# A third weighing in three passes and masks written by GpSimd, in a layer of attention and a mixture of experts

## The chip, the core and the metric

The kernel runs on one core of a Trainium2 chip. The metric is the device time of one execution in microseconds, as the median of three; lower is better. Engines are named as in the profile: PE is TensorE's matmuls, PEld its weight loads, DVE VectorE, ACT ScalarE, POOL GpSimd, SPq the queue of SyncE, which issues transfers.

## What is computed

One transformer layer over 1024 tokens of 256 features, in float32: attention with 16 query heads of 128 features over 4 key/value heads, with root mean square normalised queries and keys, a soft cap and a causal mask; then a layer norm, a mixture of 2 shared and 32 routed experts (each token takes 6), and a second layer norm.

```python
q = rmsnorm(x @ wq.T, q_gamma); k = rmsnorm(x @ wk.T, k_gamma); v = x @ wv.T    # per head
attn = 50 * tanh((q @ k.T * 128 ** -0.5) / 50)
attn = softmax(where(causal, -inf, attn)) @ v
x = layernorm(x + attn @ wo.T)
shared = mean(relu(x @ sw1 + sb1) @ sw2 + sb2 for 2 experts)
gates = top 6 of softmax(x @ router_w + router_b), renormalised
routed = sum(gates[e] * (relu(x @ rw1[e] + rb1[e]) @ rw2[e] + rb2[e]) for 32 experts)
x = layernorm(x + shared + routed)
```

## The kernel before

**Parts.** Most products are made of parts: an operand is split into a rounded copy (`..._hi`, by ScalarE) and what is left (`..._lo`, by VectorE's subtraction), and a product is three passes: hi by hi, lo by hi, hi by lo (`split3`). A whole product in float32 is one `matmul` call that the trace shows as two records.

**Front.** Keys, the first two query heads and values are projected from `xT`, squares are turned by TensorE, summed (`q_sum`, `q_var`), raised to the power -1/2 by GpSimd (`q_rinv`) and spread back by TensorE (`front_spread`). For the later heads the inverse roots go to memory and back by two transfers (`rinv_all`).

**Heads.** A head is five steps (`HEAD_STEPS`) of key tiles by query columns, up to 1024 columns together. A step's scores (`score`) go to one of two PSUM slots, ScalarE makes `tanh` of them into `capped`, VectorE adds the causal mask where a diagonal block is (`mask`), ScalarE makes `exp` into `prob`, TensorE weighs the values (`weigh`) and VectorE adds the probabilities for the softmax's sum (`add`). Steps 1 and 3 are weighed in parts (`PARTED`): ScalarE copies to `prob_hi`, VectorE subtracts to `prob_lo`, both single buffers; the other steps are weighed whole. TensorE runs `score` three steps ahead of `weigh`; between them (`early`, `late`) it projects the query head after next, turns squares and sums, and projects the output of the head before. VectorE divides and adds that to `res` (`residual`). The last head has steps of its own.

**Order.** Each engine has its own program, written out by hand; each executes in order, and semaphores join them. What moves is therefore the place of a call in one of these lists. SyncE's queue issues all transfers.

**Experts.** After the attention, 46 steps of up projection, relu, gate, split and down projection; the last step is done by halves of the tokens, then all is turned back, normalised and stored.

Of the kernel before, what the change touches and what calls it, by code (L numbers as in the profile page):

```python
# [6 lines left out]
F32R = mybir.dt.float32r  # L7
# [35 lines left out]
STEP_MASKS = (((0, 1, 128), (512, 2, 128)), (), ((0, 2, 256),), (), ((0, 1, 128), (512, 2, 128)))  # L43
# [50 lines left out]
PARTED = (1, 3)  # L94
assert all(kt < HALF for i in PARTED for _, kt, _, _ in HEAD_STEPS[i])

# [28 lines left out]

def is_parted(n):
    return n % NSTEP in PARTED and n < STEPS - NSTEP


def parted(n):  # L130

    n = min(n, STEPS - NSTEP)
    return len(PARTED) * (n // NSTEP) + sum(1 for i in PARTED if i < n % NSTEP)
# [9 lines left out]
def last_add(n):  # L143
    return sum(ADD_COUNTS[:n + 1]) - 1

# [40 lines left out]
def layer(nc, dram):  # L186
    with ExitStack() as ctx:
# [24 lines left out]
        v_hi, v_lo = sb("v_hi", [P, 2, HALF, HD], F32R), sb("v_lo", [P, 2, HALF, HD], F32R)  # L212
# [15 lines left out]
        xT = prob_sum[:].rearrange("p a b c -> p a (b c)")  # L228
# [67 lines left out]
        masked, added = signal("masked"), signal("added")  # L296
# [24 lines left out]
        mixed_raw, mixed_hi, mixed_lo = k_norm[:, 2, 0:512], v_hi[:, 0], v_lo[:, 0]  # L321
# [56 lines left out]
        last_split, last_downed = signal("last_split", NB), signal("last_downed", NB)  # L378
# [21 lines left out]
        downed = signal("downed", 2)  # L400
        y_by_dve, y_by_act = signal("y_by_dve"), signal("y_by_act")
# [5 lines left out]
        def _(sp):  # L407
            sp.dma_start(wkv[0][:, :, 0:HD], dram["wkv"][0][:, :, 0:HD]).then_inc(wk0_in.sem, 16)
            for b in range(NB):
                cols = slice(b * QB, (b + 1) * QB)  # L410
                sp.dma_start(xT[:, :, cols], dram["xT"][:, :, cols]).then_inc(x_in[b].sem, 16)
            sp.dma_start(gammas[:], dram["gammas"]).then_inc(gammas_in.sem, 16)
# [64 lines left out]
            for b in range(NB):  # L477
                tiles = slice(b * HALF, (b + 1) * HALF)
                sp.wait_ge(normed[1][0].sem, normed[1][0].value(0, min((b + 1) * HALF, NORM_ACT[1]) - 1))
                if (b + 1) * HALF > NORM_ACT[1]:  # L480
                    sp.wait_ge(normed[1][1].sem, normed[1][1].value(0, (b + 1) * HALF - NORM_ACT[1] - 1))
# [1262 lines left out]
```

## Time and profile before

| | |
|---|---|
| three runs | 667.72, 668.04, 669.33 us; median 668.04 |
| the profiled execution | 668.57 us; span 666.8 us |
| TensorE's granted clock, mean | 0.997 |
| busy: TensorE, VectorE, ScalarE, GpSimd | 96%, 77%, 60%, 9% of the span |
| bytes read from memory | 27.03 MB |

The span is from the first to the last instruction of the program; the execution's own time is 1.8 us more. Busy times of an engine are the union of its instructions' durations; matmuls overlap each other, so the distance of two starts tells what one costs. The attention part ends near 390 us, the expert part near 655.

### The profile page before, as it was taken

To read this page: it belongs to the slowest core of one execution; us is meant where nothing else is said; L and a number is where in the kernel's file an instruction comes from. 1 tells how busy PE (TensorE), PEld (TensorE's weight loads), DVE (VectorE), ACT (ScalarE), POOL (GpSimd) and SP (SyncE) were. 2 spreads that over 40 slices of the span, in tenths; PEclk is the share of its full clock that TensorE was granted. 3 is DMA by queue.
4 is the path that set the end of the run, shared out by engine and by line. 5 is a ranking of instruction groups with operands and counts; after the bars stand their busy time and mean duration, and the time that the engine had idled before them with its cause. 6 is when DMAs were issued, how large, how long until landed. Compare 5 with 4: busy or idle time off the path is not lost.

```text
span 666.8 us, 9905 instructions
## 1 busy us (share of the span) xinstructions
PE 643.4 (96%) x3188; PEld 521.2 (78%) x3188; DVE 512.5 (77%) x1028; ACT 403.3 (60%) x495; POOL 57.1 (9%) x43
## 2 busy tenths in 40 slices
PE   5999999999999999999999999999999999999994
PEld 2787778888888888888887667888888888888873
DVE  2656799999999999999898986666666666666665
ACT  5568878787788778887776455433333333333333
POOL 0311111101111011110110310000000000000001
PEclk9999999999999999999999999999999999999998
DMA  7001121010210110001120100111111111111101
GB/s 252 32 0 33 33 64 32 2 64 33 63 30 5 64 32 33 13 21 34 32 72 11 33 0 20 52 47 47 47 47 47 47 47 47 47 47 47 47 25 63
DMA packets 24307, 28.59 MB, mean 43 GB/s; under 512 B 6224, under 2 KB 20816, under 8 KB 24272
## 3 DMA queue, kind: packets, MB, share of 16 engines
q1 hardware_dynamic: 24272, 28.14, 14.0%
q8 instruction: 19, 0.31, 0.2%
q14 instruction: 16, 0.13, 0.1%
HBM read 27.03 MB, written 1.11 MB: 42 GB/s over the span
## 4 chain that ended last, share of the span: by engine, by line
PE 85%; DVE 6%; DMA 3%; issue 2%; ACT 2%; POOL 2%; SPq 0%; ACTq 0%; DVEq 0%
PE psum_attn L1283 61%; PE psum_attn L1558 18%; PE psum_attn L1329 4%; DMA rinv_all<-rinv 1%; POOL q_rinv L503 1%; DVE prob_sum L931 1%; DVE res L972 1%; DMA prob_sum<-in_xT 1%; DVE stats L1116 1%; POOL rstd L524 1%; PE psum_attn L1347 1%; DVE prob_lo L850 1%; DVE key_sum L955 0%; DVE q_sum L856 0%; DMA rinv<-q_rinv 0%
## 5 line engine op out<-in xcount | busy, mean ns | idle before, releaser
L790 ACT ACTIVATE capped<-psum_attn,b 128x1024 f32<-128x1024 f32 x44 | 49.1, 1117 | 150.5 <-PE psum_attn L1283 150.5
L1154 DVE TENSOR_TENSOR qT_lo<-prob,qT_hi 128x1024 fp32r<-128x1024 f32 x43 | 52.7, 1226 | 78.0 <-ACT qT_hi L799 78.0
L617 ACT ACTIVATE capped<-psum_attn 128x1024 f32<-128x1024 f32 (+1 forms) x80 | 75.3, 941 | 46.6 <-PE psum_attn L1283 45.9
L1283 PE MATMUL psum_attn<-x_hi,wq_hi 128*128 128x512 f32 x244 | 100.2, 411 | 0.3 <-ACT capped L779 0.3
L1283 PE MATMUL psum_attn<-x_lo,wq_hi 128*128 128x512 f32 x244 | 95.5, 391 | 0.0
L1283 PE MATMUL psum_attn<-x_hi,wq_lo 128*128 128x512 f32 x244 | 95.3, 391 | 0.0
L1283 PE MATMUL psum_attn<-prob,v_all 128*128 128x512 f32 (+3 forms) x264 | 80.7, 438 | 0.0
L637 ACT ACTIVATE prob<-capped 128x1024 f32<-128x1024 f32 (+1 forms) x80 | 77.4, 968 | 3.1 <-DVE capped L915 2.8
L1283 PE MATMUL psum_attn<-qT_hi,kT_hi 128*128 128x512 f32 (+1 forms) x192 | 72.8, 379 | 0.0
L1558 PE MATMUL psum_attn<-qT_hi,wq_hi 128*128 128x512 f32 x180 | 71.4, 397 | 1.2 <-DVE qT_lo L1154 0.6
L1558 PE MATMUL psum_attn<-qT_lo,wq_hi 128*128 128x512 f32 x180 | 71.1, 395 | 0.0
L503 POOL TENSOR_TENSOR q_rinv<-q_var,minus_half 128x8 f32<-128x8 f32 x20 | 45.8, 2291 | 294.9 <-DVE q_var L863 288.9
L1558 PE MATMUL psum_attn<-qT_hi,wq_lo 128*128 128x512 f32 x180 | 70.9, 394 | 0.0
L931 DVE TENSOR_TENSOR prob_sum<-prob_sum,prob 128x512 f32<-128x512 f32 (+3 forms) x129 | 67.3, 522 | 2.8
L1283 PE MATMUL psum_attn<-qT_lo,kT_hi 128*128 128x512 f32 (+1 forms) x192 | 66.5, 347 | 0.0
L1283 PE MATMUL psum_attn<-qT_hi,kT_lo 128*128 128x512 f32 (+1 forms) x192 | 66.4, 346 | 0.0
L972 DVE SCALAR_TENSOR_TENSOR res<-psum_attn,inv_sum,res 128x256 f32<-128x256 f32 x128 | 54.3, 476 | 4.4 <-PE psum_attn L1283 4.2
L1283 PEld LDWEIGHTS psum_attn<-prob,v_all 128*128 128x128 f32 x264 | 42.7, 190 | 18.6 <-issue 16.3
L1283 PEld LDWEIGHTS psum_attn<-x_hi,wq_hi 128*128 128x128 f32 x244 | 45.8, 188 | 13.0 <-DVE res L972 0.8
L1283 PEld LDWEIGHTS psum_attn<-x_hi,wq_lo 128*128 128x128 f32 x244 | 45.9, 188 | 11.2
L1283 PEld LDWEIGHTS psum_attn<-x_lo,wq_hi 128*128 128x128 f32 x244 | 45.8, 188 | 10.0
L1149 DVE TENSOR_TENSOR prob<-capped 128x1024 f32<-128x1024 f32 x43 | 52.4, 1219 | 0.0
(172 smaller groups left out, 1251.1 us busy)
## 6 DMA issues: line engine op xcount, KB each, us to landing
wq_raw<-in_w SPq DMA_DIRECT2D x92, 128.0 KB, 2.1
rinv_all<-rinv SPq DMA_DIRECT2D x14, 512.0 KB, 4.0
wq_raw<-in_wq SPq DMA_DIRECT2D x4, 512.0 KB, 4.1
wo_raw<-in_wo SPq DMA_DIRECT2D x4, 512.0 KB, 4.6
prob_sum<-in_xT SPq DMA_DIRECT2D x2, 512.0 KB, 5.9
res<-in_x SPq DMA_DIRECT2D x1, 1024.0 KB, 10.4
out_x<-v_all SPq DMA_DIRECT2D x2, 512.0 KB, 3.2
capped<-in_wkv SPq DMA_DIRECT2D x1, 512.0 KB, 7.0
```

Source lines behind the costliest of these rows:

```text
L503: nc.gpsimd.tensor_tensor(q_rinv[:], q_var[:], minus_half[:], ALU.pow).then_inc(q_rinv_done.sem, 1)
L524: nc.gpsimd.tensor_tensor(rstd[:, k, tiles], var_eps[:, k, tiles], minus_half[:, tiles], ALU.pow).then_inc(norm_rstd.sem, 1)
L617: nc.scalar.activation(capped[:, n % 3, 0:w], score_ps[n % 2][:, 0:w], ACT.Tanh, scale=SCALE / CAP).then_inc(tanh_done.sem, 1)
L637: nc.scalar.activation(prob[:, n % 3, 0:w], capped[:, n % 3, 0:w], ACT.Exp, scale=CAP).then_inc(exp_done.sem, 1)
L790: nc.scalar.activation(hidden[:, s, :], slot[s], ACT.Relu, bias=bias).then_inc(relu_done.sem, 1)
L931: op = nc.vector.tensor_tensor(to, to, one, ALU.add)
L972: last = nc.vector.scalar_tensor_tensor(out=res[:, i, :], in0=bank[:, k * D:(k + 1) * D], scalar=inv_sum[:, h % 2, i:i + 1], in1=res[:, i, ...
L1149: nc.vector.tensor_tensor(gated[:, s, :], hidden[:, s, :], gatesT[:], ALU.mult).then_inc(gate_done.sem, 1)
L1154: nc.vector.tensor_tensor(h_lo[:, s, :], gated[:, s, :], f32(h_hi[:, s, :]), ALU.subtract).then_inc(h_split.sem, 1)
L1283: mm = nc.tensor.matmul(out, stationary, moving, start=first and j == 0, stop=final and j == len(passes) - 1, skip_group_check=True)
L1329: mm = nc.tensor.transpose(out[:, i * P:(i + 1) * P], rows[:, i * P:(i + 1) * P], ident[:])
L1558: mm = nc.tensor.matmul(yT[d][b], stationary, moving, start=False, stop=False, skip_group_check=True)
```

## The change

1. `PARTED` now has step 4 too, for the columns from 128 on: `{1: 0, 3: 0, 4: 128}`. The step's tiles change places so that the small one (128 columns, key tile 7) comes first and stays whole, and the tiles of 512 and 384 columns are weighed in parts. `v_hi` and `v_lo` hold 6 key tiles in place of 4. Head 14's last step stays whole (`WHOLE_FROM`).
2. GpSimd masks the diagonal blocks by `affine_select` in place in `capped`, in heads 0 to 14, between its inverse roots. VectorE keeps the last head's masks.
3. VectorE's and ScalarE's lists are reordered within a head: adds apart, `sum_keys` and `inverse_sum` apart, halves of `wq_lo` in two steps, `k_lo`, `v_lo` and `q_lo` elsewhere.
4. Start: `xT` is laid out by halves and issued first; Wk's first part and the gammas are issued from ScalarE's queue; seven idle products of `ident` run ahead of the first; sums, spreads and `q_hi` of the front change places.
5. Tail: the last two down projections go half by half, the first half is turned before the second half's products, ScalarE's bias is added by quarters, and the output's second half is stored by two transfers.

```diff
-    ((1, 4, 0, 512), (1, 7, 512, 128), (1, 5, 640, 384)),
+    ((1, 4, 512, 512), (1, 7, 0, 128), (1, 5, 128, 384)),
...
-PARTED = (1, 3)
+PARTED = {1: 0, 3: 0, 4: 128}
+PART_TILES = 1 + max(kt for i, first in PARTED.items() for _, kt, col, _ in HEAD_STEPS[i] if col >= first)
...
+WHOLE_FROM = STEPS - NSTEP - 1
 def is_parted(n):
-    return n % NSTEP in PARTED and n < STEPS - NSTEP
+    return n % NSTEP in PARTED and n < WHOLE_FROM
...
         @block.sync
-            sp.dma_start(wkv[0][:, :, 0:HD], dram["wkv"][0][:, :, 0:HD]).then_inc(wk0_in.sem, 16)
             for b in range(NB):
-                cols = slice(b * QB, (b + 1) * QB)
-                sp.dma_start(xT[:, :, cols], dram["xT"][:, :, cols]).then_inc(x_in[b].sem, 16)
-            sp.dma_start(gammas[:], dram["gammas"]).then_inc(gammas_in.sem, 16)
+                sp.dma_start(xT[:, b], dram["xT"][b]).then_inc(x_in[b].sem, 16)
...
         @block.gpsimd
+            def mask(n):
+                pool.wait_ge(tanh_done.sem, tanh_done.at(n))
+                for first, blocks, stride in masks_of(n):
+                    part = capped[:, n % 3, first:first + blocks * stride].rearrange(
+                        "p (b c) -> p b c", b=blocks)[:, :, 0:P]
+                    last = nc.gpsimd.affine_select(out=part, in_=part, compare_op=ALU.is_ge, fill=MASKED, base=0,
+                                                   pattern=[[0, blocks], [1, P]], channel_multiplier=-1)
+                last.then_inc(masked.sem, 1)
+            for t in range(len(FRONT) - 1):
+                inverse_root(t)
+            mask(0)
+            inverse_root(len(FRONT) - 1)
+            for n in range(STEPS - NSTEP):
+                h, i = divmod(n, NSTEP)
+                if n + 2 < STEPS - NSTEP and masks_of(n + 2):
+                    mask(n + 2)
+                if i == 2 and h + 2 < H:
+                    inverse_root(nth(h + 2))
...
         @block.scalar
+            act.dma_start(wk0, dram["wk0"]).then_inc(wk0_in.sem, 16)
+            act.dma_start(gammas[:], dram["gammas"]).then_inc(gammas_in.sem, 16)
...
-                    if is_parted(n + 1):
+                    if is_parted(n + 1) and i != 3:
                         prob_hi_part(n + 1)
                 if i == (2 if h == H - 1 else 3):
                     o_hi(NB * h)
+                if i == 3 and n + 1 < STEPS and is_parted(n + 1):
+                    prob_hi_part(n + 1)
...
         @block.vector
-            wq_lo_part(0)
+            for c in range(DC):
+                wq_lo_part(0, c)
+            front_variance(0)
             wkv_lo_part(1)
-            front_variance(0)
...
                 if i == 0:
+                    if h >= 1:
+                        add(n - 1, 0)
                     if 2 <= h + 1 < H:
                         normalise(h + 1, 0)
+                    if h >= 1:
+                        add(n - 1, 1)
+                    if h == H - 2:
+                        o_lo(NB * (h - 1) + 1)
+                        prob_lo_part(n + 1)
+                    if 2 <= h + 1 < H:
                         normalise(h + 1, 1)
                     if h >= 1:
-                        add(n - 1)
+                        add(n - 1, 2)
+                    if 1 <= h < H - 2:
                         o_lo(NB * (h - 1) + 1)
-                    mask(n + 2)
-                    add(n)
-                    if is_parted(n + 1):
+                    add(n, 0, 1)
+                    if h < H - 2 and is_parted(n + 1):
                         prob_lo_part(n + 1)
+                    add(n, 2)
...
         @block.tensor
+            for _ in range(7):
+                nc.tensor.matmul(psum[:, 7, 0:P], ident[:], ident[:], start=True, stop=True)
...
-                    if is_parted(n):
+                    if is_parted(n) and col >= PARTED[i]:
                         passes = split3(v_hi[:, g % 2, kt, :], v_lo[:, g % 2, kt, :],
...
-            front_spread(5)
             for n in range(STEPS):
                 if n + 3 < STEPS:
                     score(n + 3)
+                if n == 0:
+                    front_spread(5)
...
+            for d in range(DC):
+                down_ahead(d, 0)
+            down_last(0)
+            down_ahead(0, 1)
+            turn_result(0)
+            down_ahead(1, 1)
+            down_last(1)
+            turn_result(1)
```

VectorE's list from the subtraction for step 3 to the adds of step 4, in one head, before (`prob_lo` is that subtraction, `res` the residual, `oT_lo` the output's split, `key_sum` the softmax's sum):

```order
L850 TENSOR_TENSOR prob_lo<-prob,prob_hi 128x1024
L915 TENSOR_TENSOR capped<-capped,causal 128x128
L915 TENSOR_TENSOR capped<-capped,causal 128x256
L972 SCALAR_TENSOR_TENSOR res<-psum_attn,inv_sum,res 128x256 x4
L949 TENSOR_TENSOR oT_lo<-psum_attn,oT_hi 128x512
L931 TENSOR_TENSOR prob_sum<-prob_sum,prob 128x512 x2
L955 TENSOR_REDUCE key_sum<-psum_attn 128x4
L958 RECIPROCAL inv_sum<-key_sum 128x4
```

The same place after:

```order
L901 TENSOR_TENSOR prob_lo<-prob,prob_hi 128x1024
L1031 SCALAR_TENSOR_TENSOR res<-psum_attn,inv_sum,res 128x256 x4
L987 TENSOR_TENSOR prob_sum<-prob_sum,prob 128x512
L1005 TENSOR_TENSOR oT_lo<-psum_attn,oT_hi 128x512
L901 TENSOR_TENSOR prob_lo<-prob,prob_hi 128x896
L987 TENSOR_TENSOR prob_sum<-prob_sum,prob 128x512
L1011 TENSOR_REDUCE key_sum<-psum_attn 128x4
L1031 SCALAR_TENSOR_TENSOR res<-psum_attn,inv_sum,res 128x256 x2
L1017 RECIPROCAL inv_sum<-key_sum 128x4
```

The masks are gone, and a subtraction of 896 columns stands between the output's split and the second add.

ScalarE's list from the copy for step 3 (`prob_hi`) into the next head, after (`capped` is tanh, `prob<-capped` exp):

```order
L688 ACTIVATE prob_hi<-prob 128x1024
L656 ACTIVATE capped<-psum_attn 128x1024
L678 ACTIVATE prob<-capped 128x1024
L700 ACTIVATE oT_hi<-psum_attn 128x512
L688 ACTIVATE prob_hi<-prob 128x896
L656 ACTIVATE capped<-psum_attn 128x1024
L678 ACTIVATE prob<-capped 128x1024
L656 ACTIVATE capped<-psum_attn 128x512
L678 ACTIVATE prob<-capped 128x1024
L688 ACTIVATE prob_hi<-prob 128x1024
L700 ACTIVATE oT_hi<-psum_attn 128x512
```

Before, the list was the same without the copy of 896 columns.

TensorE's last weighing of a head, after; before it was three whole products (`prob,v_all`) of 512, 128 and 384 columns:

```order
L1365 MATMUL psum_attn<-prob_hi,v_hi 128x512
L1365 MATMUL psum_attn<-prob_hi,v_lo 128x512
L1365 MATMUL psum_attn<-prob_lo,v_hi 128x512
L1365 MATMUL psum_attn<-prob,v_all 128x128
L1365 MATMUL psum_attn<-prob_hi,v_hi 128x384
L1365 MATMUL psum_attn<-prob_hi,v_lo 128x384
L1365 MATMUL psum_attn<-prob_lo,v_hi 128x384
```

## Rows read from the trace of the kernel before

**Rows 1.** The page: busy us, share and instructions of each engine.
```profile
PE 643.4 (96%) x3188; PEld 521.2 (78%) x3188; DVE 512.5 (77%) x1028; ACT 403.3 (60%) x495; POOL 57.1 (9%) x43
```

**Rows 2.** The chain of waits: start us, us, what; one head to the next.
```profile
198.29 9.90 PE psum_attn L1283 x45
...
219.40 9.89 PE psum_attn L1283 x45
```

**Rows 3.** Timeline of TensorE in one head: start us, us, engine, line, op, tiles.
```profile
201.96 0.39 PE L1283 MATMUL psum_attn<-x_hi,wq_hi 128*128 128x512 f32 x1
...
216.67 0.40 PE L1283 MATMUL psum_attn<-prob_hi,v_hi 128*128 128x512 f32 x1
...
217.37 0.28 PE L1283 MATMUL psum_attn<-wo_hi,oT_hi 128*128 128x256 f32 x1
...
219.96 1.89 PE L1283 MATMUL psum_attn<-prob,v_all 128*128 128x512 f32 x6
...
221.91 0.39 PE L1283 MATMUL psum_attn<-qT_hi,kT_lo 128*128 128x512 f32 x1
```

**Rows 4.** Timeline of ScalarE, same head.
```profile
202.16 1.03 ACT L617 ACTIVATE capped<-psum_attn 128x1024 f32<-128x1024 f32 x1 [0.79 <-PE psum_attn L1283]
...
210.74 1.07 ACT L646 ACTIVATE prob_hi<-prob 128x1024 fp32r<-128x1024 f32 x1
```

**Rows 5.** Windows: us, busy us of PE, PEld, DVE, ACT, POOL, clock, DMA.
```profile
180.00:210.00 30.00, 30.00 (x159) 24.32 (x158) 28.25 (x58) 24.94 (x33) 2.54 (x1) 1.00 0.13 37
```

**Rows 6.** Timeline of VectorE, same head.
```profile
199.16 1.66 DVE L972 SCALAR_TENSOR_TENSOR res<-psum_attn,inv_sum,res 128x256 f32<-128x256 f32 x4
...
213.34 1.22 DVE L850 TENSOR_TENSOR prob_lo<-prob,prob_hi 128x1024 fp32r<-128x1024 f32 x1
...
217.57 1.41 DVE L931 TENSOR_TENSOR prob_sum<-prob_sum,prob 128x512 f32<-128x512 f32 x2
...
219.44 0.69 DVE L955 TENSOR_REDUCE key_sum<-psum_attn 128x4 f32<-128x512 f32 x1 [0.47 <-PE psum_attn L1329]
```

**Rows 7.** Groups by line: engine, op, tiles, shapes, count, busy us, mean ns.
```profile
L915 DVE TENSOR_TENSOR capped<-capped,causal 128x256 f32<-128x256 f32 (+1 forms) x80 | 26.7, 366 | 1.6 <-ACT capped L617 1.6
...
L494 POOL TENSOR_SCALAR_AFFINE_SELECT causal<-causal 128x256 f32<-128x256 f32 x1 | 0.4, 408 | 0.0
```

**Rows 8.** Timeline of GpSimd: the first q_rinv and one in a head.
```profile
20.74 1.65 POOL L503 TENSOR_TENSOR q_rinv<-q_var,minus_half 128x8 f32<-128x8 f32 x1 [18.59 <-DVE q_var L863]
...
213.52 2.54 POOL L503 TENSOR_TENSOR q_rinv<-q_var,minus_half 128x8 f32<-128x8 f32 x1 [18.53 <-DVE q_var L863]
```

**Rows 9.** Timeline of the start: the first transfers and TensorE.
```profile
0.75 0.67 SPq L408 DMA_DIRECT2D capped<-in_wkv  x1
...
7.00 5.39 PE L1283 MATMUL psum_attn<-prob_sum,capped 128*128 128x512 f32 x8 [7.00 <-DMA prob_sum<-in_xT]
...
12.23 3.60 PE L1283 MATMUL psum_attn<-prob_sum,wq_raw 128*128 128x512 f32 x8
...
15.66 1.04 PE L1329 MATMUL psum_attn<-ident,q_square 128*128 128x128 f32 x8
```

**Rows 10.** Timeline of TensorE: its waits in the attention part.
```profile
19.90 1.26 PE L1329 MATMUL psum_attn<-ident,prob 128*128 128x128 f32 x8 [0.44 <-DVE q_sum L856]
...
53.55 1.09 PE L1347 MATMUL psum_attn<-ident,q_rinv 128*128 128x128 f32 x8 [1.46 <-POOL q_rinv L503]
...
81.28 0.50 PE L1283 MATMUL psum_attn<-prob_hi,v_hi 128*128 128x512 f32 x1 [0.83 <-DVE prob_lo L850]
...
354.68 0.50 PE L1283 MATMUL psum_attn<-prob_hi,v_hi 128*128 128x512 f32 x1 [1.38 <-DVE prob_lo L850]
```

**Rows 11.** Timeline of the tail.
```profile
656.58 1.42 DVE L1116 BATCH_NORM_STATS2 stats<-psum_attn 128x6 f32<-128x256 f32 x4
...
658.46 1.42 DVE L1116 BATCH_NORM_STATS2 stats<-psum_attn 128x6 f32<-128x256 f32 x4
...
661.91 1.35 SPq L482 DMA_DIRECT2D out_x<-v_all  x2
```

More of the change, by code:

```diff
@@ L144, in last_add, with add_onto @@
     return sum(ADD_COUNTS[:n + 1]) - 1
+def add_onto(n, k):
+    b, (c0, c1) = adds_of(n)[k][:2]
+    for m in range(n, n - NSTEP, -1):
+        for j in reversed(range(k if m == n else ADD_COUNTS[m])):
+            b_there, (d0, d1) = adds_of(m)[j][:2]
+            if b_there == b and d0 < c1 and c0 < d1:
+                return last_add(m) - ADD_COUNTS[m] + 1 + j
 NSTEPS = NWHOLE + NROUTED
@@ L495, in _, with inverse_root @@
                                     pattern=[[0, 2], [1, P]], channel_multiplier=-1).then_inc(mask_made.sem, 1)
[L496 removed]
+            def inverse_root(t):
                 pool.wait_ge(q_var_done.sem, q_var_done.at(t))
@@ L685, in _ @@
             v_copy(2, 5)
-            for b in range(NB):
-                q_hi(1, b)
             v_copy(3, 6)
@@ L690, in _ @@
             leave_front(-3, 7)
+            for b in range(NB):
+                q_hi(1, b)
             leave_front(-2, 8)
@@ L920, in prob_lo_part, with add @@
                 dve.wait_ge(prob_hi_done.sem, prob_hi_done.at(m))
-                lo(prob_lo[:, 0:w], prob[:, n % 3, 0:w], prob_hi[:, 0:w]).then_inc(prob_split.sem, 1)
-            def add(n):
+                first = PARTED[n % NSTEP]
+                lo(prob_lo[:, first:w], prob[:, n % 3, first:w], prob_hi[:, first:w]).then_inc(prob_split.sem, 1)
+            def add(n, *parts):
                 h, i = divmod(n, NSTEP)
                 dve.wait_ge(exp_done.sem, exp_done.at(n))
-                for k, (b, (c0, c1), first, second) in enumerate(adds_of(n)):
+                for k in parts or range(ADD_COUNTS[n]):
+                    b, (c0, c1), first, second = adds_of(n)[k]
                     to = prob_sum[:, h % 2, b, c0:c1]
@@ L1057, in _ @@
                 if i == 2:
-                    mask(n + 2)
-                    add(n)
+                    if h >= 1:
+                        sum_keys(h - 1, 1)
+                    add(n, 0)
                     if h >= 1:
@@ L1300, in project @@
                         pe.wait_ge(x_in[b].sem, x_in[b].at(0))
-                    whole = wq_raw if j == 0 else wkv[0]
-                    passes = [(whole[:, c, w], xT[:, c, cols]) for c in range(DC)]
+                    whole = wq_raw if j == 0 else wk0
+                    passes = [(whole[:, c, 0:HD], xT[:, b, c, :]) for c in range(DC)]
                 else:
```

159 lines of the change are left out of this document (89 added, 70 removed), and 2 rows, old and new, of the table STEP_ADDS.

## The prediction

> **What bounds the kernel now.** I read the engines' totals first: TensorE is busy 643.4 of 666.8 us, VectorE 512.5, ScalarE 403.3 [rows 1]. A busy TensorE may still hide waits, because its matmuls overlap, so the chain of waits came next: through the middle of the attention part it is nothing but matmuls, and it repeats: 198.29 and 219.40 us are the same place in two neighbouring heads, so a head takes 21.11 us [rows 2]. Inside a head I compared starts, not durations: three passes of a weighing in parts run from 216.67 to 217.37, 0.23 us each [rows 3], and in the timeline of the whole head no start is later than its passes make it. So a head costs what its matmuls cost, and only fewer passes there, or waits elsewhere, can move the time. TensorE's timeline gives those: the start, where the first matmul comes at 7.00 us and the first eight are slow [rows 9], 0.44 us on q_sum at 19.90, 1.46 us on q_rinv at 53.55, and twice a late prob_lo, at 81.28 and 354.68 [rows 10]. The expert part after 400 us has no such wait and its loop isn't in the diff; the tail is a chain over four engines [rows 11].
>
> **Part 1: the third weighing in parts.** In the last step of heads 0 to 13 the tiles of 512 and 384 columns go from one whole product to three passes; the tile of 128 stays whole. Before: six records start at 219.96 us, and the second pass of the next group starts at 221.91; less that group's first pass of 0.23 it is 1.72 us [rows 3]. After: 0.70 for 512 columns, 0.70 x 384/512 = 0.52 for 384 (a fixed cost per pass may add 0.05), and for the whole 128 its share of the 1024 columns of before, 1.72/8 = 0.22. Sum 1.44 to 1.49. Saved 0.23 to 0.28, I take 0.27 x 14 = 3.8 us.
>
> It is paid for elsewhere. ScalarE gets a copy of 896 columns: 1.07 x 896/1024 = 0.94 us [rows 4]. VectorE gets a subtraction of 896, 1.22 x 0.875 = 1.07 us [rows 6], and loses the masks, 26.7 us over 80, some 1.6 us a head [rows 7]. The load is no worry (28.25 and 24.94 of 30 us now) [rows 5]; the order is. There is one prob_hi, so the new copy waits for step 3's weighing to end: 217.37, where the next group starts, plus the 0.17 by which a pass outlives its slot: 217.54 [rows 3]. Copy done at 218.5, subtraction at 219.6, and TensorE asks for it at 219.96: 0.35 us to spare. ScalarE is in order: behind the waiting copy stand tanh and exp of the next head's first step (3 us later than now), tanh and exp after them, and a copy, by the copy's row about a microsecond each and half for the short tanh: busy until near 223.2. TensorE asks for that first exp only after the next head's scores and one projection, past 223, and the pause of 0.79 us before the tanh of 202.16 takes up the rest [rows 4]. VectorE behind the new subtraction: one of the two adds of 217.57 (0.70), key_sum (0.69), a reciprocal (0.18) and four residual instructions (1.66), less some 0.08 us of overlap at each of four seams, end at 222.5 [rows 6]. TensorE needs the last of them for the next head's first projection: 201.96 [rows 3] plus a head of 21.11 less 0.27, so 222.8. 0.3 us to spare. In heads 1, 5 and 9 half of wq_lo (0.6 us) stands ahead and TensorE waits 0.25 us more than now: +0.7 us for the three.
>
> **Part 2: masks on GpSimd.** The nearest row is the constants' affine select, 0.41 us for 256 columns, in place of VectorE's masks of 0.37 on average [rows 7]; by it the five are at most 2.0 us a head beside a q_rinv of 2.54, on an engine otherwise free. Each follows its tanh and its exp comes a whole step (some 4 us) later; only the next head's first mask stands behind q_rinv, which ends at 216.1 [rows 8], and its exp moves to 219. Cost 0, if the two engines don't hinder each other. In one way they do: q_rinv takes 1.65 us at 20.74 but 2.54 at 213.52, where prob_lo, running since 213.34, had 1.04 us to go [rows 6, 8]; prob_lo stayed at 1.22. So GpSimd waits for a running VectorE subtraction. Whether VectorE would wait for a running mask no row shows; the bounds are 0 and all of 2.0 us a head. By my walk the masks start near 209.3, 216.1 and 220.6, beside a pause of VectorE and residual instructions that read PSUM, so I take 0.
> The Trainium skill ("SBUF — State Buffer", "Who interferes with whom") says that a VectorE instruction with two SBUF inputs and a GpSimd one that reads SBUF exclude each other, and that the second to come waits for the whole of the first. The trace agrees for GpSimd (the 0.89 us longer q_rinv). By that rule the other half, an add that waits for a mask, happens where the two meet.
>
> **Part 3: the start.** xT is issued first, in the place of the transfer at 0.75 us that takes 0.67 [rows 9], in rows of one piece, and Wk's first part goes over ScalarE's queue. Taken: 1.0 us earlier (0.7 for the issue, 0.3 for the bytes no longer ahead; bounds 0 and 2). The first eight records take 5.23 us (7.00 to 12.23), the next eight of the same width 3.43 (12.23 to 15.66) [rows 9]: the lower and then the upper level of TensorE's clock, 1.8 us lost. Seven idle products of 128 columns from 1.8 us on run some 3 us, to 4.8, and x comes at 6.0. Whether the clock has risen by then, with a pause before it, no row tells. Bounds 0 and 1.8, I take 0.9. q_sum moves ahead of wkv_lo, so the wait at 19.90 goes, 0.6 us with the slot it delays. The spread that waited 1.46 us for q_rinv at 53.55 moves behind a score of 1.4 us; next late is the last normalisation, on which the projection after it waits 0.7: gain 0.7 [rows 10]. Start together: 3.2 us.
>
> **Part 4: two late prob_lo.** TensorE idled 0.83 us before 81.28 and 1.38 before 354.68, with the 0.17 of an outlived slot 1.0 and 1.55 [rows 10]. Both subtractions stood behind normalisations that wait for the rinv transfer, behind adds and a mask. In head 1 the mask (0.33) and two adds (1.0) leave the way: wait gone, 1.0 us. In head 14 a normalisation, adds and the mask go behind it, so it is ready 2 us earlier, but the q_lo for the last head then comes 0.35 us late: gain 1.2.
>
> **Part 5: the tail.** The first half is turned ahead of the second half's products, and its statistics start 1.1 us before 656.58. But the second half's stay near 658.5, since VectorE does the first half's ahead of them [rows 11]. What is left is that the last pieces of the output are smaller; the two transfers are issued from 661.91 to 663.26 and the span ends at 666.8 [rows 11]. Bounds +0.5 and -1.5; I take -0.5.
>
> **Sum.** -3.8 + 0.7 - 3.2 - 1.0 - 1.2 - 0.5 = -9.0 us. The profiled execution took 668.57, 0.53 above the median of 668.04, so 659.0 for a median.
>
> **Rivals.**
> A, the start gives less: the clock rises only with the real products, and x is earlier by its issue alone. For it: no row of a raised clock after a pause; against: the added work is of the kind that raised it. It costs 0.9 + 0.3 to 1.0 of the sum: 660.3.
> B, the third weighing waits: a margin of 0.3 us is used up by a hop or a queue that I didn't count, and every head stands 0.3 us, which is all it gained. For it: weighing, copy, subtraction, weighing is a chain without cover; against: VectorE idles before key_sum at 219.44 today [rows 6]. 14 x 0.3 = 4: 663.
> C, GpSimd's masks hold VectorE up. All five in full are 2.0 us a head, against 1.2 us of VectorE's pauses (1.75 of 30) [rows 5] plus 0.5 saved. Only the mask whose tanh ends at 220.6 meets the tight place: 0.41 less 0.3 there, at worst 0.4 a head: +2 to +5 us, 661 to 664. The skill's rule above gives this where masks meet adds.
> D, slower than before, by ScalarE: the queue behind the copy that waits for step 3 isn't empty when the next head's scores arrive, each head hands its delay on, and the period becomes ScalarE's own. It decides from 9.0/14 = 0.65 us a head; at 1 us a head 673. For it: five instructions behind one wait; against: the pause of 0.79 us right after them [rows 4] and a load of 17.6 (24.94/30 of 21.11) plus 0.9 in 20.8 us.
> E, the change doesn't do what it says: fewer passes, but a pass costs what its weights' loading costs. Starts of 0.23 us for 512 columns speak against it [rows 3]; then no gain in part 1: 662.
>
> **How the numbers follow.** Forecast 0.50 (its own range 656.5 to 661), A 0.16, B 0.14, C 0.12, D 0.05, E 0.03. The range for 8 in 10 takes in A, most of B and C and, below, a clock that is up at once and an earlier x: 655.8 to 664.3. What a measurement can tell from no change is 0.3%, 2 us, so faster means below 666: the forecast, A, E and nearly all of B and C: 0.92; within 0.3% 0.04 (parts of B, C and D), slower 0.04.
>
> **What would show it.** A head of 20.8 us between equal places of the chain; 1.44 to 1.49 us for the last weighing; no late start before it, nor before the next head's first projection (0.4 us after heads 1, 5, 9); masks of 0.3 to 0.5 us, some longer behind a prob_lo; a first product at 6.0 us; no wait for q_rinv at 52 us and none for prob_lo in heads 1 and 14. VectorE durations above 0.69 us for 512 columns beside a mask would show C; a head above 21 us with a late tanh would show D and make the prediction wrong.

## The result and the profile after

The changed kernel takes 659.77 us (median of four, 659.29 to 660.38) and the kernel before 668.25 beside it: a ratio of 0.9872, with a 95% interval of 0.9854 to 0.9889. The forecast was 659.0. In the profiled executions 668.57 became 660.38, and the span 666.8 became 658.5.

The page of the changed kernel: its span, and the busy time of each engine, to be held against [rows 1].

```profile
span 658.5 us, 10189 instructions
PE 642.3 (98%) x3230; PEld 528.7 (80%) x3230; DVE 499.0 (76%) x971; ACT 409.5 (62%) x511; POOL 83.8 (13%) x118
```

The chain of waits after, two pieces that are the same place in neighbouring heads (start, length, what):

```profile
186.10 6.50 PE psum_attn L1365 x40
...
206.93 6.50 PE psum_attn L1365 x40
```

A plain head now takes 20.83 us where [rows 2] gave 21.11: 0.28 less, where 0.27 was forecast. TensorE's busy time fell by 1.1 us alone (the new idle products add 3.2 us to it), so busy totals don't say where 8.2 us went. Starts of the same product in both timelines do. "Head h" is the second pass of the first score product in the head's fourth step, which TensorE issues as head h's weighings begin. It is the second pass because the first starts 0.53 us ahead of it behind a whole product and 0.23 us behind one in parts.

| TensorE starts | before | after | gained by then |
|---|---|---|---|
| first product | 7.00 | 5.05 | 1.95 |
| first projection of parts | 16.46 | 13.84 | 2.62 |
| first score | 45.58 | 42.10 | 3.48 |
| head 1 | 72.64 | 69.34 | 3.30 |
| head 2 | 95.08 | 90.17 | 4.91 |
| head 14 | 348.71 | 341.50 | 7.21 |
| head 15 | 368.45 | 360.27 | 8.18 |
| first whole down projection (experts) | 394.73 | 386.47 | 8.26 |
| end of the span | 666.79 | 658.55 | 8.24 |

So the start gave 3.5, head 0 took back 0.2, head 1 gave 1.6, the twelve heads from 2 to 13 only 2.3 (12 x 0.28 would be 3.4), head 14 1.0, and the tail nothing. What TensorE waited for after, in total, times and longest:

```profile
PE psum_attn L1365 <- DVE res L1031: 1.5, 4, 0.8
PE psum_attn L1365 <- DVE prob_lo L901: 1.1, 1, 1.1
PE psum_attn L1641 <- DVE qT_lo L1345: 0.8, 1, 0.8
```

The first row is what the twelve heads lack: 0.2 us each behind heads 1, 5 and 9, where half of `wq_lo` stands in VectorE's way, and with the slot of an outlived product the next pass is 0.4 late, 1.2 in all (the fourth, 0.8, is in the last head). The first of the three, and a new wait for a tanh in head 14:

```profile
91.72 0.50 PE L1365 MATMUL psum_attn<-x_hi,wq_hi 128*128 128x512 f32 x1 [0.23 <-DVE res L1031]
348.34 0.47 PE L1365 MATMUL psum_attn<-qT_hi,kT_hi 128*128 128x512 f32 x1 [0.41 <-ACT capped L656]
```

The second row of the waits is a new wait in head 0. Here it is in the timeline (columns: start, length, engine, line, tile, and in brackets the idle time before and what ended it):

```profile
65.42 0.95 ACT L688 ACTIVATE prob_hi<-prob 128x896 fp32r<-128x896 f32 x1 [1.49 <-PE psum_attn L1365]
65.87 0.60 PE L1411 MATMUL psum_attn<-ident,prob_sum 128*128 128x128 f32 x4
66.41 1.09 DVE L901 TENSOR_TENSOR prob_lo<-prob,prob_hi 128x896 fp32r<-128x896 f32 x1 [1.58 <-ACT prob_hi L688]
67.55 0.50 PE L1365 MATMUL psum_attn<-prob_hi,v_hi 128*128 128x512 f32 x1 [1.08 <-DVE prob_lo L901]
```

In every other head a half of the previous head's output projection stands between the turned sums and the third weighing. Head 0 has no previous head, so TensorE is there while the subtraction has just begun.

### The profile page after: what moved, and what is told of

Read it like the earlier page. It is cut to its first block, busy times and chain, and to the rows that moved or that the text cites. A ratio compares the mean times of both kernels' runs of the same rounds, so it can differ in the third digit from the quotient of the medians.

```text
span 658.5 us, 10189 instructions
## 1 busy us (share of the span) xinstructions
PE 642.3 (98%) x3230; PEld 528.7 (80%) x3230; DVE 499.0 (76%) x971; ACT 409.5 (62%) x511; POOL 83.8 (13%) x118
## 3 DMA queue, kind: packets, MB, share of 16 engines
HBM read 27.03 MB, written 1.11 MB: 43 GB/s over the span
## 4 chain that ended last, share of the span: by engine, by line
PE 88%; DVE 7%; issue 2%; ACT 2%; POOL 1%; DVEq 0%; POOLq 0%; ACTq 0%
PE psum_attn L1365 63%; PE psum_attn L1641 19%; PE psum_attn L1411 4%; DVE res L1031 1%; DVE prob_sum L987 1%; PE psum_attn L1429 1%; ACT prob_hi L688 1%; DVE key_sum L1011 1%; DVE stats L1195 1%; POOL rstd L564 1%; DVE prob_lo L901 1%; PE psum_attn L1361 1%; ACT k_norm L789 0%; DVE wq_lo L901 0%; PE psum_attn L1621 0%
## 5 line engine op out<-in xcount | busy, mean ns | idle before, releaser
L1641 PE MATMUL psum_attn<-qT_hi,wq_hi 128*128 128x512 f32 x184 | 73.2, 398 | 2.1 <-DVE qT_lo L1345 0.8
L1641 PE MATMUL psum_attn<-qT_lo,wq_hi 128*128 128x512 f32 x184 | 72.7, 395 | 0.0
L1641 PE MATMUL psum_attn<-qT_hi,wq_lo 128*128 128x512 f32 x184 | 72.5, 394 | 0.0
L1365 PE MATMUL psum_attn<-qT_hi,kT_hi 128*128 128x512 f32 (+1 forms) x192 | 68.5, 357 | 0.4 <-ACT capped L656 0.4
L688 ACT ACTIVATE prob_hi<-prob 128x1024 fp32r<-128x1024 f32 (+1 forms) x44 | 45.2, 1026 | 37.9 <-PE psum_attn L1365 36.9
L987 DVE TENSOR_TENSOR prob_sum<-prob_sum,prob 128x512 f32<-128x512 f32 (+3 forms) x129 | 65.1, 505 | 0.3
L1365 PE MATMUL psum_attn<-prob,v_all 128*128 128x512 f32 (+3 forms) x208 | 59.6, 410 | 0.0
L901 DVE TENSOR_TENSOR prob_lo<-prob,prob_hi 128x1024 fp32r<-128x1024 f32 (+1 forms) x44 | 51.8, 1177 | 6.4 <-ACT prob_hi L688 6.4
```

What stands on the lines that cost most here:

```text
L688: nc.scalar.activation(prob_hi[:, first:w], prob[:, n % 3, first:w], ACT.Copy).then_inc(prob_hi_done.sem, 1)
L901: return nc.vector.tensor_tensor(out, whole, f32(hi), ALU.subtract)
L987: op = nc.vector.tensor_tensor(to, to, one, ALU.add)
L1365: mm = nc.tensor.matmul(out, stationary, moving, start=first and j == 0, stop=final and j == len(passes) - 1, skip_group_check=True)
L1641: mm = nc.tensor.matmul(yT[d][b], stationary, moving, start=False, stop=False, skip_group_check=True)
```

## The experiments

All are the changed kernel with one edit unless said. Medians are of 4 to 12 executions; the ratio is to the kernel before, measured beside each group of four. That kernel's own median was 669.0, 671.7 and 670.2 us in the three groups, each on a chip of its own, and the changed kernel itself was measured only in the third, so effects below some 2 us are read from TensorE's starts in the traces, one execution each.
The kernel before spread most: its executions with a mean granted clock of 0.995 and more took 667.8 to 670.4 us, those with 0.992 or 0.993, most of the second group's and many of the third's, 670.2 to 672.2. So the ratios of these groups come out somewhat better than the 0.9872 above (see 4 for where such a loss can lie).

| kernel | us | ratio (95%) | span |
|---|---|---|---|
| third weighing whole | 660.72 | 0.9878 (0.9861-0.9894) | 659.2 |
| masks on VectorE | 660.50 | 0.9880 (0.9864-0.9896) | 658.5 |
| head 0's last step whole | 660.12 | 0.9866 (0.9850-0.9882) | 658.4 |
| before + third weighing alone | 684.23 | 1.0235 (1.0220-1.0250) | 680.9 |
| no idle products | 661.51 | 0.9854 (0.9835-0.9873) | 660.2 |
| one queue at the start | 660.67 | 0.9842 (0.9824-0.9861) | 659.2 |
| masks three times | 663.42 | 0.9878 (0.9855-0.9901) | 661.6 |
| four orders mended | 657.68 | 0.9795 (0.9776-0.9814) | 656.2 |
| the changed kernel again | 660.58 | 0.9851 (0.9834-0.9867) | 658.9 |
| head 14 and tail as before | 660.87 | 0.9858 (0.9839-0.9876) | 659.6 |
| before + third weighing + one order | 671.33 | 1.0022 (1.0010-1.0033) | 669.9 |
| best | 656.37 | 0.9796 (0.9780-0.9812) | 655.3 |

**1. The third weighing whole again.**

```diff
-PARTED = {1: 0, 3: 0, 4: 128}
+PARTED = {1: 0, 3: 0}
```

> The changed kernel with the last step of every head weighed whole again, all else as changed. Theory: a head costs what its passes cost, so 14 heads give back 0.28 us each (+3.9), less the waits that stand in the changed kernel only because of the new subtraction (1.1 us at 66.2 in head 0, 0.4 us each in heads 1, 5 and 9: 2.3 in all): 659.8 + 1.6 = 661.4, and a plain head of 21.1 us. Rival (the waits had eaten the gain, or a pass costs what its weights' loading costs): 659.8 or less, and a plain head still of 20.8.

The span is 0.7 us longer, and a plain head is back at 21.11. By the starts, head 0 gains 1.05 us (head 1 at 68.38, first score at 42.19), the heads from 1 to 13 lose 2.3, head 14 gains 0.66, as its wait for a tanh is gone, and the rest nothing; 0.1 is the start. The first theory holds, though the sum was smaller than the 1.6 expected: the 3.9 us of passes saved in the changed kernel are paid back to four fifths by waits that stand there only with the new copy and subtraction (1.3 in head 0, 1.2 behind heads 1, 5 and 9, 0.66 in head 14). Of the 8.2 us gained, 7.5 do not need the third weighing in parts.

**2. Masks back on VectorE**, `mask(n + 2)` ahead of the adds of steps 0 and 2 and of the residual in step 3.

> The changed kernel with the masks of the diagonal blocks back on VectorE, one ahead of the adds of steps 0, 2 and 3. Theory (the moved masks bring nothing by themselves): VectorE has pauses of 0.89, 0.66 and 0.36 us in a plain head (before 102.36, 106.04 and 108.47), 1.9 in all, and the masks take 1.6, so 659.8 to 660.8, I take 660.3. Rival (the third subtraction only fits because the masks left): the mask ahead of the residual pushes the last residual past TensorE's demand, 0.3 to 1.0 us a head: 664 to 673, with waits of TensorE on res in every head.

One head's length of the changed kernel (first row) and of this one (busy time of PE, PEld, DVE, ACT and POOL, instructions in brackets, then clock, transfers' share, GB/s):

```profile
187.00:207.80 20.80, 20.80 (x120) 17.84 (x119) 18.48 (x37) 18.16 (x24) 4.22 (x6) 1.00 0.09 27
```

```profile
187.00:207.80 20.80, 20.80 (x120) 17.86 (x119) 19.79 (x42) 18.15 (x24) 2.50 (x2) 1.00 0.09 27
```

VectorE is busy 1.3 us more of 20.8, and TensorE doesn't notice: heads 2 to 13 are slower by 0.2 us in all, head 0 and head 14 by 0.3 each. The spans are equal only because this execution's start was 0.8 us faster, as none or one of its first products was slow (see 5), where the changed kernel's eight took 4.73 us:

```profile
5.29 3.70 PE L1365 MATMUL psum_attn<-prob_sum,k_norm 128*128 128x512 f32 x8 [0.30 <-DMA k_norm<-in_wk]
```

So moving the masks to GpSimd was worth 0.8 us, next to none of it in a plain head. The theory holds; the rival is gone.

**3. Head 0's last step whole**, all others in parts.

```diff
-    return n % NSTEP in PARTED and n < WHOLE_FROM
+    return n % NSTEP in PARTED and n < WHOLE_FROM and n != NSTEP - 1
```

> The changed kernel with the last step of head 0 alone weighed whole. In head 0 no output projection stands between step 3's weighing and step 4's, so TensorE asks at 66.5 for a prob_lo that is ready at 67.5. Theory: the wait of 1.1 us goes, passes for 0.27 come: -0.8, 659.0. Rival (the delay is handed on to the next wait, as that for the last residual or a normalisation): 659.8, no change.

Head 1 comes 1.14 us earlier than in the changed kernel, 0.08 of it by the start, and 1.05 is still there at the tail's second statistics, so the rival, a delay that is handed on, is gone. Yet the span is only 0.17 shorter: the last output transfer landed 3.5 us after its issue instead of 2.6. By the traces the theory holds; the medians (660.12 and 659.77) show nothing of it.

**4. Is it the passes or the order that costs?** The kernel before with the third weighing in parts, its copy and subtraction placed, and nothing else moved; and then the same with one of the new orders. In both, head 14's last step is in parts too.

```diff
 # VectorE, step 3
-                    add(n)
+                    add(n, 1)        # add(n, 0) now ahead of o_lo
 # VectorE, step 4
-                    inverse_sum(h, 0)
+                    sum_keys(h, 0)
                     residual(h - 1, 1, 1)
+                    inverse_sum(h, 0)
```

> The kernel before with the third weighing in parts and only its own copy and subtraction placed (both behind those of the output), masks on VectorE, all other orders as before. Theory (the reordering is what makes room): two adds stand between the new subtraction and the last residual where the changed kernel has one, so each head stands 0.3 to 0.5 us for res, which is what the passes give: 668.2 with +-1.5. Rival (order does not matter, the pauses take it up): 668.2 - 3.9 = 664.3.

> The kernel before with the third weighing in parts (684.2), and of the new VectorE orders only this: one of step 3's two adds ahead of the output's low part, one behind the new subtraction; the reciprocal between the residual's pairs. Masks stay on VectorE. Theory (what made each head of that kernel wait 0.7 us for res, and 1.8 in heads with wq_lo, is the 0.95 us of VectorE work more behind the new subtraction: an add of 0.6, and a reciprocal whose sum isn't ready): waits gone in plain heads, 0.9 left in the three others: 684.2 - 10 x 0.7 - 3 x 0.95 = 674.4. Rival (the masks on VectorE or a late copy of ScalarE cause it): 684 as before.

The first took 684.2 us: both theories missed, the loss was 15 us (14.1 in spans). VectorE behind the new subtraction in that kernel:

```profile
223.12 1.09 DVE L853 TENSOR_TENSOR prob_lo<-prob,prob_hi 128x896 fp32r<-128x896 f32 x1 [0.96 <-ACT prob_hi L647]
224.13 1.41 DVE L935 TENSOR_TENSOR prob_sum<-prob_sum,prob 128x512 f32<-128x512 f32 x2
225.47 0.68 DVE L959 TENSOR_REDUCE key_sum<-psum_attn 128x4 f32<-128x512 f32 x1
226.18 0.18 DVE L962 RECIPROCAL inv_sum<-key_sum 128x4 f32<-128x4 f32 x1
226.29 1.66 DVE L976 SCALAR_TENSOR_TENSOR res<-psum_attn,inv_sum,res 128x256 f32<-128x256 f32 x4
```

and in the changed kernel:

```profile
213.08 1.09 DVE L901 TENSOR_TENSOR prob_lo<-prob,prob_hi 128x896 fp32r<-128x896 f32 x1 [0.36 <-ACT prob_hi L688]
214.09 0.69 DVE L987 TENSOR_TENSOR prob_sum<-prob_sum,prob 128x512 f32<-128x512 f32 x1
214.69 0.68 DVE L1011 TENSOR_REDUCE key_sum<-psum_attn 128x4 f32<-128x512 f32 x1
215.29 0.87 DVE L1031 SCALAR_TENSOR_TENSOR res<-psum_attn,inv_sum,res 128x256 f32<-128x256 f32 x2
216.07 0.17 DVE L1017 RECIPROCAL inv_sum<-key_sum 128x4 f32<-128x4 f32 x1
216.16 0.84 DVE L1031 SCALAR_TENSOR_TENSOR res<-psum_attn,inv_sum,res 128x256 f32<-128x256 f32 x2
```

From the subtraction's start to the residual's end it is 4.8 us there and 3.9 here. The difference is one add (0.6), and a reciprocal that stands still until its sum is written, where here two residual instructions fill the gap. TensorE's waits of the two kernels:

```profile
PE psum_attn L1287 <- DVE res L976: 12.0, 13, 2.4
```

```profile
PE psum_attn L1307 <- DVE res L990: 3.8, 4, 1.5
```

The first kernel waits 0.53 us in each plain head, 0.7 with the slot, and 1.6 behind each of heads 1, 5 and 9 with wq_lo, where its theory had 0.3 to 0.5.

With that order alone, masks still on VectorE, the plain heads no longer wait, and heads 2 to 13 are 0.83 us shorter each: 671.3 us. The second theory holds (9.8 us expected, 12.9 in medians, 11.0 in spans, 10.0 of them in heads 2 to 13). And 671.3 is still not faster than the kernel before: without the other orders the passes' gain is spent in head 0 (1.0 us longer than before), in the heads with wq_lo (0.9 us late each) and in head 14 (2.0 longer). In head 14 two things meet. TensorE waits 2.09 us for prob_lo, where the kernel before waits 1.38 [rows 10], and right behind that wait the granted clock is at its lower level; the second row is a window of three microseconds, with the clock third from its end:

```profile
355.77 0.50 PE L1307 MATMUL psum_attn<-prob_hi,v_hi 128*128 128x512 f32 x1 [2.09 <-DVE prob_lo L863]
357.00:360.00 3.00, 3.00 (x11) 2.41 (x10) 2.74 (x8) 1.06 (x1) 0.00 (x0) 0.51 0.00 0
```

Its passes of 512 columns start 0.43 us apart there instead of 0.23, and the same products take 1.6 us longer than in the kernel before. The first kernel shows it as well, behind a wait of 2.99 us. In the traces of the kernel before and of the changed kernel the clock stays up in head 14.

**5. The start.** No idle products; and Wk's first part and the gammas back on SyncE, ahead of and behind the input.

> The changed kernel without TensorE's seven idle products. The changed kernel has three records at the lower clock level after its first real product at 5.05 us (pitches 1.01, 0.85, 0.55), the kernel before has four (0.99, 0.85, 0.85, 0.82). Theory: the idle products bring the rise of the clock forward; without them four or five records are slow and the span grows by 0.4 to 1.3 us, I take 0.7: 660.5. Rival (the rise comes when it comes, whatever ran before): same pitches, 659.8.

> The changed kernel with Wk's first part issued on SyncE ahead of the input, and the gammas behind it, as the kernel before had them; the input's layout in whole rows stays. Theory: the queue is half of what the start gained: the input lands some 0.7 us later (one issue of 0.67 us and 256 KB ahead of it), first product at 5.8 instead of 5.05, 660.5. Rival 1 (all of the 1.95 us is the layout): first product at 5.1, 659.8. Rival 2 (all of it is the queue): first product at 7.0, 661.7.

The changed kernel's idle products, Wk's eight products, then the next, and the same without idle ones:

```profile
1.83 3.36 PE L1361 MATMUL psum_attn<-ident 128*128 128x128 f32 x14 [1.83 <-POOL ident L510]
5.05 4.73 PE L1365 MATMUL psum_attn<-prob_sum,k_norm 128*128 128x512 f32 x8
9.61 0.59 PE L1365 MATMUL psum_attn<-prob_sum,wq_raw 128*128 128x512 f32 x1
```

```profile
4.97 6.33 PE L1363 MATMUL psum_attn<-prob_sum,k_norm 128*128 128x512 f32 x8 [4.97 <-DMA k_norm<-in_wk]
11.13 1.45 PE L1363 MATMUL psum_attn<-prob_sum,wq_raw 128*128 128x512 f32 x3
```

Eight products take 4.6 us with them and 6.2 without: the span grows by 1.65, above the 0.4 to 1.3 expected. Before they took 5.2 [rows 9]. So in this pair of executions an earlier input is worth little alone: 2.0 us earlier, its eight products ended only 1.1 us earlier (11.13 against 12.23), as six of them instead of four started 0.85 us apart and not 0.43. The idle products are worth more than the 0.9 forecast, most likely because the input is earlier, and then the two terms of the forecast are not independent.
With one queue the first product comes at 5.38, 0.33 later (the theory said 5.8, the first rival 5.1), and one more product is slow: 0.6 us in all. This kernel has both the second queue and the input's place ahead of Wk's part undone, so the two together are worth 0.33 of the 1.95 us. The rest came with the new layout of the input and of Wk's part, which stayed, and with chance: the two kernels of experiment 4 have the start of the kernel before, and their first products came at 5.93 and 6.81 us where its own came at 7.00. No run changes the layout alone.

**6. GpSimd beside VectorE.** Each mask written three times.

> The changed kernel with every mask of GpSimd written three times over (the same values), its event after the third: 4 us more of GpSimd in a head. Theory (a running mask holds VectorE's instructions with two inputs in SBUF): adds and subtractions of VectorE that start beside a mask last up to 0.4 us longer, in all 0.5 to 1 us a head, and the masked exp comes 1.3 us later; some of it reaches TensorE: 661 to 665, I take 662. Rival (the engines do not hinder each other, the 0.24 us at 69.41 in head 1 is chance): VectorE's durations stay, and with slack of 2 us or more before each masked exp the time stays 659.8.

```profile
213.30 1.99 POOL L540 TENSOR_SCALAR_AFFINE_SELECT capped<-capped 128x128 f32<-128x128 f32 x4
214.92 1.31 DVE L911 TENSOR_TENSOR prob_lo<-prob,prob_hi 128x896 fp32r<-128x896 f32 x1 [0.36 <-ACT prob_hi L698]
216.28 0.50 PE L1375 MATMUL psum_attn<-prob_hi,v_hi 128*128 128x512 f32 x1
```

The subtraction that began beside the last repeats took 1.31 instead of 1.09, and the weighing behind it starts 0.13 us late, in every head from 1 to 14; heads 1, 5 and 9 lose 0.2 to 0.3. With 0.7 us in head 0, where q_rinv stands behind the longer mask, that makes the 3.0 us of the longer span. The theory holds. The same is in the changed kernel, on a smaller scale. An add that takes 0.68 alone:

```profile
69.38 0.41 POOL L530 TENSOR_SCALAR_AFFINE_SELECT capped<-capped 128x256 f32<-128x256 f32 x1 [3.64 <-ACT capped L656]
69.41 0.92 DVE L987 TENSOR_TENSOR prob_sum<-prob_sum,prob 128x512 f32<-128x512 f32 x1
```

and a mask of VectorE (0.28 alone) beside a long subtraction of GpSimd in the last head, with TensorE waiting for the residual behind it:

```profile
363.25 1.43 POOL L547 TENSOR_TENSOR v_lo<-k_norm,v_hi 128x512 fp32r<-128x512 f32 x1 [13.48 <-ACT v_hi L627]
363.43 1.39 DVE L968 TENSOR_TENSOR capped<-capped,causal 128x128 f32<-128x128 f32 x1
364.74 0.86 DVE L1031 SCALAR_TENSOR_TENSOR res<-psum_attn,inv_sum,res 128x256 f32<-128x256 f32 x2
365.66 0.38 PE L1365 MATMUL psum_attn<-wo_hi,oT_hi 128*128 128x256 f32 x1 [0.78 <-DVE res L1031]
```

VectorE is longer by 0.24 where the two overlap by 0.38, and by 1.11 where they overlap by 1.25. Residual instructions beside a mask or a q_rinv, over a hundred of them, are longer by 0.01 at most: they read PSUM and take one tensor from SBUF. The Trainium skill ("SBUF — State Buffer", "Who interferes with whom") says that whoever issues first keeps the shared ports for the whole instruction and the other stands still; the trace agrees, but for some 0.14 us of each overlap.

**7. Four orders mended, and a better kernel.** Head 0's last step whole; wq_lo's halves in VectorE's pauses; head 14's last add ahead of the second normalisation; in the last head the residual ahead of the mask. Then a fifth and sixth: head 14's low part of the queries ahead of two adds, and the tail's order.

```diff
 # heads 1, 5, 9
+                    wq_lo_part(g + 1, 0)      # step 2, ahead of square_sum
                     residual(h - 1, 1, 0)
+                    wq_lo_part(g + 1, 1)      # step 3, between the pairs
                     residual(h - 1, 0, 0)
 # last head
-            mask(n + 3)
             residual(H - 2, 0, 0)
+            mask(n + 3)
 # the sixth, TensorE's tail: all down_ahead first, then
+            down_last(0)
+            down_last(1, (0,))
+            turn_result(0)
+            down_last(1, (1,))
+            turn_result(1)
```

> The changed kernel with four orders mended: head 0's last step whole; the two halves of wq_lo in heads 1, 5 and 9 moved into VectorE's pauses before q_sum and between the residual's two pairs; in head 14 the last add ahead of the second normalisation, as the exp and so the tanh behind it wait for it; in the last head the residual, which reads PSUM, ahead of the mask that stands 1.39 us beside GpSimd's subtraction. Theory, wait by wait: -1.1, -1.2 (3 x 0.4), -0.5, -0.8: 656.2. Rival (the delays are handed on): only head 0's is kept, 658.7.

> The changed kernel with head 0's last step whole, wq_lo in the pauses and the last head's residual ahead of the mask, as in the kernel with four orders mended (657.7, three of the four paid), and two more: in head 14 the low part of the last head's queries ahead of two adds that nothing waits for (the wait of 0.58 us had gone over to it), and in the tail all other products ahead of the last step's, the first half turned between the last two groups of the second, VectorE's output rows ahead of both statistics. Theory: 0.58 and 1.2 us less: 655.9. Rival (the tail's chain over GpSimd and the output's transfers take it back): 657.1.

> The changed kernel once more, for a comparison on one chip with the three kernels beside it: 659.8 by its earlier runs, with the rise of TensorE's clock anywhere between 5.8 and 7.6 us (worth up to 0.8 us).

The first gained 2.3 us of span, of 3.6 expected. By the starts: 1.06 in head 0, 1.33 in the three heads with wq_lo, 0.65 in the last head, less 0.6 in the last transfer (3.2 us) and 0.1 in the start. Head 14's edit gained nothing, since the wait (0.41 us, 0.58 with its slot) moved from ScalarE's tanh to the low part of the queries; the fifth edit freed 0.4 of it. The best kernel takes 656.37 us, and the changed kernel on the same chip 660.58: 4.2 us less, with ratios to the kernel before of 0.9796 (0.9780 to 0.9812) and 0.9851 (0.9834 to 0.9867), whose intervals don't touch.
Its tail brought nothing of the 1.2 expected. The last transfer is issued at 651.06, 1.08 us earlier than the changed kernel's less the 3.37 gained until the experts (655.51 - 3.37 = 652.14), but it took 3.8 us to land, where the changed kernel's took 2.6. First the changed kernel's output transfers (size, time from issue to landing), then the best one's:

```profile
out_x<-v_all SPq DMA_DIRECT2D x1, 512.0 KB, 3.0
out_x<-v_all SPq DMA_DIRECT2D x1, 256.0 KB, 2.2
out_x<-v_all ACTq DMA_DIRECT2D x1, 256.0 KB, 2.6
```

```profile
out_x<-v_all SPq DMA_DIRECT2D x1, 512.0 KB, 3.0
out_x<-v_all SPq DMA_DIRECT2D x1, 256.0 KB, 3.0
out_x<-v_all ACTq DMA_DIRECT2D x1, 256.0 KB, 3.8
```

In the changed kernel the large one is issued at 652.61 and lands at 655.58, just as the last is issued at 655.51. In the best one it is issued at 649.62 and lands 1.6 us after the last one's issue.

**8. Head 14's VectorE order and the tail's order put back**, the small transfers kept.

> The changed kernel with two orders put back, which the trace keeps apart: head 14's VectorE order as in every other head, and in the tail both halves' products ahead of both turns, as before (the small output transfers stay). Theory: head 14 gives back the 1.0 to 1.3 us that it gained; the tail gives nothing back but gains 0.9, as the changed kernel's second statistics start at 651.09 where those of before less the 8.27 gained until then would at 650.19: 659.8 + 1.2 - 0.9 = 660.1. Rival on the tail (turning the first half early is what brings the end forward): +0.5 instead of -0.9: 661.5.

Head 14 gives back 0.77 us (prob_lo is waited for twice, 2.3 us in total, instead of once), less than 1.0 to 1.3. The tail: the second statistics start at 651.20, and less the 1.15 lost by then that is 1.04 earlier than in the changed kernel, as the theory has it. But the end is only 0.13 better than the starts before it. The large transfer is now issued at 654.64, the last at 655.62, and that one lands 3.5 us later:

```profile
out_x<-v_all ACTq DMA_DIRECT2D x1, 256.0 KB, 3.5
```

So turning the first half early costs the second half's chain 1.0 us, and the end comes 0.9 back by a shorter last transfer. That it is shorter because the first half's 512 KB are out of the way fits both traces but isn't shown (see the last section). Neither theory had that.

## Why the prediction held, and where its steps missed

**The sum held (9.0 forecast, 8.2 measured), several terms did not; the misses went in both directions.** That they nearly cancel is luck: 2.4 too much for the third weighing and 0.5 for the tail, 1.1 too little for the start, 0.7 too little for heads 1 and 14 taken without the third weighing, and 0.3 in heads 2 to 13 that no term had.

*Part 1, the third weighing: mis-sized, 3.1 forecast, 0.7 measured (0.6 without the difference of the starts).* The passes were right: 0.28 us a head. The waits were not. The step that failed is "14 heads": the walk was made in one head of the middle, where an output projection covers copy and subtraction, and was applied to head 0, which has none. There TensorE stands for 1.08 us and the next product is 1.3 late, which is rival B's mechanism, in one head instead of fourteen. Heads 1, 5 and 9 pay 0.4 each, 1.2 instead of 0.7; the prediction's own list of signs has these 0.4 us, its sum has 0.25. And head 14 waits for a tanh, which costs 0.66 and stands in no term. Both margins were real in plain heads: no wait there, while 0.9 us more of VectorE work (experiment 4) brought a wait of 0.7, so the one before the projection was some 0.2. The one before the weighing was thinner than it looked: 0.22 us more (experiment 6) made it 0.13 late, so 0.1.

*Part 2, masks on GpSimd: cost 0 held.* Putting them back changes 0.2 us in heads 2 to 13 and 0.8 in all. But the step said that no row shows whether VectorE waits for GpSimd. One did: the kernel before had in its last head such a pair as experiment 6 shows, an add of 128 columns (0.29 alone) that took 1.28 us beside GpSimd's subtraction:

```profile
371.43 1.29 POOL L507 TENSOR_TENSOR v_lo<-k_norm,v_hi 128x512 fp32r<-128x512 f32 x1 [28.58 <-ACT v_hi L588]
371.58 1.28 DVE L931 TENSOR_TENSOR prob_sum<-prob_sum,prob 128x128 f32<-128x128 f32 x1
```

Rival C was real in its mechanism and wrong in its size, as the masks fall mostly beside instructions that read PSUM.

*Part 3, the start: mis-sized, 3.2 forecast, about 4.3 measured* (head 1's gain in the kernel with the third weighing whole, 4.26). The input came 1.95 earlier instead of 1.0, though not for the reason given: place and queue gave 0.33, the rest is layout, for which the step had no price, and up to 1.1 of chance (experiment 5). Of the others, q_sum gave 0.86 instead of 0.6 and q_rinv 0.9 instead of 0.7. The clock's 0.9 looks like 0.67 in the starts, but experiment 5 shows that the idle products carry 1.6, since the earlier input alone would have met a slower clock. Rival A fell.

*Part 4:* head 1's late prob_lo [rows 10] gave 1.3 (1.0 forecast; it is head 1's gain in the kernel with the third weighing whole). Head 14 gained 0.97 instead of 1.2. Its prob_lo is in time, but what comes late instead is a tanh by 0.58, and not the low part of the queries by 0.35. The order itself is worth 0.77 (experiment 8); without the third weighing head 14 would gain 1.6.

*Part 5, the tail: 0.5 forecast, nothing measured.* The step said that the second statistics would stay where they were. They start 0.9 us later (651.09, against 658.46 [rows 11] less 8.26), as VectorE stands for TensorE's second half:

```profile
651.09 1.42 DVE L1195 BATCH_NORM_STATS2 stats<-psum_attn 128x6 f32<-128x256 f32 x4 [1.19 <-PE psum_attn L1621]
```

The shorter last transfer makes up for it: 2.6 us from issue to landing, where the kernel before had 3.5 for its 512 KB.

Rival D (ScalarE's queue) and rival E (no gain in passes) fell with the 20.83 us of a head.

## What to carry to other kernels

A walk through a steady head says nothing of the first and the last: do it once more there, where the work that covers a chain isn't there. In a pipeline with tenths of a microsecond to spare, one add and one reciprocal moved were worth 0.8 us a head and the whole change of arithmetic 0.28, so count what stands in an engine's queue between a new instruction and the next one that is waited for. And look for rows of a mechanism in the whole trace, not near the change: here the row stood in the last head.

## What the hardware showed beyond that

- **The clock's rise moves from run to run.** With the same idle products from 1.82 us on, up to three of the products after 5 us ran at the lower of the two levels (1.2 and 2.4 GHz; the level is read here from the distance of starts, 0.85 and 0.43 us for 512 columns), and the first at the upper level started anywhere from 5.8 to 8.1 us in ten executions; between the changed kernel and the fastest of them that alone is 0.8 us. Without idle products four to six were slow: with the first product at 7.00, 5.93, 6.81 and 4.97, the first fast one started at 10.5, 10.2, 11.9 and 10.7. A product 2 us earlier did not bring the rise forward.
- **A wait of 2 us in mid-kernel was followed by the lower level of the clock.** In head 14 of the two kernels of experiment 4 TensorE stood 2.99 and 2.09 us for prob_lo, and behind it the granted clock was at its lower level (0.50 from 365.2 to 368.5 us, 0.51 from 357 to 360), which cost about 1.6 us in the second; behind the 1.38 us of the kernel before it stayed at 1.00. The executions of that kernel with a mean clock of 0.993 instead of 0.997 took some 2 us longer, which would fit the same fall in head 14, but none of them has a trace. If so, removing that wait was worth more than its 1.38 us.
- **The last transfer** of 256 KB landed 2.6 us after its issue in seven of the nine executions that left the tail as changed. It took 3.5 and 3.8 in the two kernels whose large transfer landed 1.6 to 2.0 us after the last one's issue, so a large transfer in the way is a likely reason. But it also took 3.5 and 3.2 in the other two of the nine (head 0's last step whole, four orders mended), where the large one landed 0.07 us after that issue, as in the seven. What decides is open; it ate 0.9 and 0.6 us of what they had gained.
